# Layers 1 and 2 of a recommendation tower, moved from (layer, output) rows on partitions to samples on partitions

## The edit

U is made with samples on the partitions: each field's transposed columns are the stationary operand and the 32 columns of W1 and W2 move. Layer 0's sums are made so too (clipped columns stationary, pick0 moving). VectorE multiplies U and z by broadcasts along the free axis, 8 outputs by 16 by 16 an instruction; z is read from PSUM. ScalarE clips 256 elements of one output at a time and its accumulator output gives their sum, which is z of that layer. Layers 1 and 2 of a tile both run beside the next tile, the last part of layer 2 one tile later on ScalarE. The repeats (select), the sums by pick12, ps_sum, and the DMAs of U and z are gone; z and the dense columns are transposed once per chunk for the top layers. RING grows from 4 to 5, ZRING from 2 to 3, and the last chunk has two tiles.

```diff
-RING = 4
-ZRING = 2
-NZ = NK
+RING = 5
+ZRING = 3
+HALF = O // 2
+NZ = 4
+LAYER_AFTER = (2, 3, 8, 10)
+NIN = L * O + DENSE
...
-CHUNKS = [(0, 4), (4, 4), (8, 4), (12, 2), (14, 1), (15, 1)]
+CHUNKS = [(0, 4), (4, 4), (8, 4), (12, 2), (14, 2)]
 NCHUNK = len(CHUNKS)
-NJOBS = 7
-SHARE = 3
+NJOBS = 8
...
-        u_all = sb("u_all", [P, BANK])
-        u_sb = sb("u_sb", [P, 2, BANK])
+        u_sb = sb("u_sb", [P, 2, L - 1, O, F])
         zprods = sb("zprods", [P, ZRING, PIECE])
-        zs = sb("zs", [P, 2, P])
-        ztop = sb("ztop", [P, NB, P])
+        zt = sb("zt", [P, NB, NIN])
+        ztop = sb("ztop", [NIN, WIDE])
...
+                layer, half = i // 2, i % 2
+                if layer == 0:
+                    dve.wait_ge(u_ready, s + 1)
+                    dve.wait_ge(added, NG * (s + 1))
+                else:
+                    dve.wait_ge(z1_ready, s + 1)
                 if n >= ZRING:
-                    dve.wait_ge(zadded, n - ZRING + 1)
-                nc.vector.tensor_tensor(piece(zprods[:, n % ZRING, :]), over_f(z_bank(s, i)[:, :]),
-                                        over_g(u_sb[:, s % 2, :]), ALU.mult).then_inc(zprods_ready, 1)
+                    dve.wait_ge(zsummed, n - ZRING + 1)
+                z = ps_z[s % 2][:, O * layer:O * (layer + 1)]
+                u = u_sb[:, s % 2, layer, HALF * half:HALF * (half + 1), :]
+                into = zprods[:, n % ZRING, :].rearrange("p (o g f) -> p o g f", o=HALF, g=F)
+                nc.vector.tensor_tensor(into, z.unsqueeze(1).unsqueeze(3).to_broadcast([P, HALF, F, F]),
+                                        u.unsqueeze(2).to_broadcast([P, HALF, F, F]),
+                                        ALU.mult).then_inc(zprods_ready, 1)
...
+                for n in range(NP):
+                    if t == 0 and n == 2 * NZ:
+                        dve.wait_ge(xt_ready, NK * NC)
+                        for d in range(1, FB):
+                            inner_product(nc.vector, 0, d, 0).then_inc(first_inner_ready, 1)
                     product(t, n)
-            for s in (NB - 1, NB):
-                for i in range(NZ):
-                    layer_product(s, i)
+                    if t and n in LAYER_AFTER:
+                        layer_product(t - 1, LAYER_AFTER.index(n))
+            for i in range(NZ):
+                layer_product(LAST, i)
...
+                if s >= 2:
+                    act.wait_ge(zprods_ready, NZ * (s - 1))
+                nc.scalar.activation(u_sb[:, s % 2, :, :, :], ps_misc[:, :].rearrange("p (f l o) -> p l o f", f=F, l=2),
+                                     ACT.Copy).then_inc(u_ready, 1)
+            def layer_sum(s, i):
                 n = NZ * s + i
+                layer, half = i // 2, i % 2
                 act.wait_ge(zprods_ready, n + 1)
-                z = zprods[:, n % ZRING, :]
-                nc.scalar.activation(z, z, ACT.Relu, bias=bias12_sb[:, 0:1]).then_inc(zclip_ready, 1)
+                for m in range(HALF):
+                    o = O * layer + HALF * half + m
+                    z = zprods[:, n % ZRING, FF * m:FF * (m + 1)]
+                    last = nc.scalar.activation(z, z, ACT.Relu, bias=bias12_sb[:, o:o + 1],
+                                                accum_out=zt[:, s, O + o:O + o + 1])
+                last.then_inc(zsummed, 1)
+            def keep_z(s):
+                act.wait_ge(zsummed, NZ * s + 2)
+                nc.scalar.activation(ps_z[s % 2][:, O:2 * O], zt[:, s, O:2 * O], ACT.Copy)
+                nc.scalar.activation(zt[:, s, 0:O], ps_z[s % 2][:, 0:O], ACT.Copy).then_inc(z1_ready, 1)
...
+            for t in range(NB):
+                steps, more, jobs = t >= 1, t + 1 < NB, top_jobs(t)
+                if steps:
+                    evacuate(t, 1, 1)
                     clip(t - 1, "C")
-                if 1 <= t < NB:
-                    evacuate(t, 1, 1)
-                if steps:
-                    keep_sums(t - 1)
-                if t >= NB:
-                    for i in range(NZ):
-                        layer_clip(t - 1, i)
-                        for n, j, _ in top_jobs(t)[SHARE * i:SHARE * (i + 1)]:
-                            top(n, j)
-                    continue
                 evacuate(t, 3, 0)
                 evacuate(t, 3, 1)
-                if steps:
-                    layer_clip(t - 1, 0)
+                if t >= 2:
+                    layer_sum(t - 2, 3)
                 keep_u(t)
                 square(t)
+                if steps:
+                    layer_sum(t - 1, 0)
                 clip(t, "A")
                 if steps:
-                    layer_clip(t - 1, 1)
+                    layer_sum(t - 1, 1)
+                    keep_z(t - 1)
                 clip(t, "squares")
-                jobs = top_jobs(t)
-                first_layer = len(jobs) == 4
                 if jobs:
                     act.wait_ge(top_loaded, 16 * NTOP)
-                if first_layer:
-                    top(*jobs[0][:2])
-                    top(*jobs[1][:2])
-                if t + 1 < NB:
+                early = 3 if len(jobs) > 1 else 0
+                for n, j in jobs[:early]:
+                    top(n, j)
+                if more:
                     for k in (0, 2):
                         for c in range(NC):
                             evacuate(t + 1, k, c)
-                if steps:
-                    layer_clip(t - 1, 2)
-                if first_layer:
-                    top(*jobs[2][:2])
-                    top(*jobs[3][:2])
-                elif jobs:
-                    top(*jobs[0][:2])
+                for n, j in jobs[early:]:
+                    top(n, j)
                 clip(t, "B")
                 if steps:
-                    layer_clip(t - 1, 3)
+                    layer_sum(t - 1, 2)
                 clip(t, "inner")
-                if t + 1 < NB:
+                if more:
                     evacuate(t + 1, 1, 0)
-            keep_sums(NB + 1)
+            clip(LAST, "C")
+            layer_sum(LAST - 1, 3)
+            for n, j in top_jobs(NB):
+                top(n, j)
+            layer_sum(LAST, 0)
+            layer_sum(LAST, 1)
+            keep_z(LAST)
+            layer_sum(LAST, 2)
+            layer_sum(LAST, 3)
             for j in range(NJOBS):
...
+                if group == "A" and t >= 2:
+                    pe.wait_ge(zprods_ready, NZ * (t - 1))
                 count = {"squares": 2, "inner": 3}.get(group, FB)
                 for i in range(count):
-                    last = nc.tensor.matmul(ps_sum[0:ROWS, 0:P], pick0_sb[:], relus[:, n % RELUS, P * i:P * (i + 1)],
+                    last = nc.tensor.matmul(ps_z[t % 2][:, 0:O], relus[:, n % RELUS, P * i:P * (i + 1)], pick0_sb[:],
                                             start=(group == "A" and i == 0), stop=(group == "C" and i == count - 1))
-                    if i == count - 1:
-                        last.then_inc(added, 1)
-                    yield
-            def repeat_z(s, i):
-                if i == 0:
-                    pe.wait_ge(zs_ready, s + 1)
-                if NZ * s + i:
-                    pe.wait_ge(zprods_ready, NZ * s + (i if s < NB - 1 else 0))
-                if s == NB - 1 and i:
-                    pe.wait_ge(pair_ready, NP * NB)
-                for g in range(FB):
-                    last = nc.tensor.matmul(z_bank(s, i)[:, P * g:P * (g + 1)], select_sb[:, FB * i + g, :],
-                                            zs[:, s % 2, :], start=(g == 0), stop=(g == FB - 1),
-                                            skip_group_check=True)
-                last.then_inc(z_done, 1)
-            def add_layer(s, i, *sums):
-                n = NZ * s + i
-                pe.wait_ge(zclip_ready, n + 1)
-                beside = chain(*sums)
-                for m in range(F):
-                    x = F * i + m
-                    q = 1 + x % 3
-                    last = nc.tensor.matmul(ps_sum[ROWS * q:ROWS * (q + 1), 0:P], pick12_sb[:],
-                                            zprods[:, n % ZRING, P * m:P * (m + 1)],
-                                            start=(x < 3), stop=(x >= FB * F - 3))
-                    if q == 3:
-                        next(beside, None)
-                last.then_inc(zadded, 1)
-                for _ in beside:
-                    pass
+                last.then_inc(added, 1)
 
             def make_u(s):
                 misc_free(s, "u")
                 pe.wait_ge(xt_ready, NK * NC * (s + 1))
-                for c in range(NC):
...
-                    for j in range(NK):
-                        last = nc.tensor.matmul(ps_misc[ROWS * j:ROWS * (j + 1), :], wu_sb[:, c, :],
-                                                columns(s, j, c), start=(c == 0), stop=(c == NC - 1))
+                for f in range(F):
+                    for c in range(NC):
+                        last = nc.tensor.matmul(ps_misc[:, ROWS * f:ROWS * (f + 1)],
```

(180 more changed lines are left out.)

59 lines of the change are left out of this document (10 added, 49 removed).

## The computation

```python
# ids [2048,16]; tables of 1000 to 12500 rows of 256; W_top1 [64,512], W_top2 [512,256], W_top3 [256,1]; all float32
e = stack([tbl_f[ids[:, f]] for f in range(16)], axis=1)          # [B, F, E] = [2048, 16, 256]
xk, outs = e, []
for i in range(3):                                                # Ws [3, 16, 256], bs [3, 16]
    z = einsum('bfe,bge->bfge', e, xk).reshape(B, F * F, E)
    z = swapaxes(z, 1, 2)                                         # [B, E, F*F]
    z = einsum('bcl,oc->bol', z, Ws[i]) + bs[i][None, :, None]    # contracts E, leaves 256 pairs of fields
    z = sum(relu(z), axis=-1)                                     # [B, 16]
    outs.append(z)
    xk = broadcast_to(z[:, :, None], (B, F, E))                   # layers 1 and 2 see only z
h = concatenate([*outs, dense_ctx], axis=1)                       # [B, 64]
h = relu(h @ W_top1 + b_top1); h = relu(h @ W_top2 + b_top2)
y = h @ W_top3                                                    # [B, 1]
```

## Where the time went without the edit

| | before |
|---|---|
| time, median of 3 | 756.01 us (755.86 to 756.56) |
| profiled execution | 756.48 us, span 754.7 us |
| PE busy | 628.9 us (83%), 6768 matmuls |
| DVE busy | 585.9 us (78%), 267 instructions |
| ACT busy | 344.9 us (46%), 385 instructions |
| POOL busy | 452.2 us (60%) |
| chain that ended last | PE 58%, ACT 15%, DVE 14%, issue 9% |

### Its profile

One profiled execution on the slowest core, in us unless ns is written; L12 is line 12 of the kernel. 1 busy time (PEld: TensorE's weight loads), 2 busy tenths in 40 slices (PEclk: granted clock), 3 DMA queues, 4 the chain that ended last, 5 costly groups with the idle time before them and its releaser, 6 DMA issues.

```text
span 754.7 us, 15530 instructions
## 1 busy us (share of the span) xinstructions
PE 628.9 (83%) x6768; PEld 353.5 (47%) x6768; DVE 585.9 (78%) x267; ACT 344.9 (46%) x385; POOL 452.2 (60%) x305
## 2 busy tenths in 40 slices
PE   2699888888787898988897889989888889986666
PEld 1255454444445454545454444545444454543455
DVE  0999797979798897979796988979796979973040
ACT  1435363644445364546443463546463453523333
POOL 6788887685849586775758495866758450700000
PEclk9999899999999999999999999999999999998676
DMA  6432212122121313030212213030312200000000
GB/s 215 115 89 77 76 54 84 46 72 56 53 74 39 91 25 105 12 105 26 84 46 57 67 36 92 18 113 11 99 32 71 55 7 10 10 11 1 1 3 1
DMA packets 21999, 42.27 MB, mean 56 GB/s; under 512 B 9158, under 2 KB 11289, under 8 KB 21788
## 3 DMA queue, kind: packets, MB, share of 16 engines
q0 software_dynamic: 12288, 33.57, 15.5%
q1 hardware_dynamic: 9644, 7.70, 3.9%
HBM read 36.15 MB, written 0.01 MB: 48 GB/s over the span
## 4 chain that ended last, share of the span: by engine, by line
PE 58%; ACT 15%; DVE 14%; issue 9%; POOL 2%; DMA 1%; ACTq 0%; DVEq 0%
PE ps L503 18%; DVE prods L306 14%; PE ps L574 11%; ACT zprods L396 10%; PE ps L561 9%; PE ps L482 6%; PE ps L622 5%; PE ps L588 4%; PE ps L546 4%; PE ps L609 2%; POOL gathered L227 2%; ACT xt L350 2%; ACT relus L371 2%; ACT zs L383 1%; DVE zprods L319 1%
## 5 line engine op out<-in xcount | busy, mean ns | idle before, releaser
L306 DVE TENSOR_TENSOR prods<-ps,xt 128x2048 f32<-128x2048 f32 x192 | 429.2, 2283 | 12.4 <-ACT xt L350 10.7
L227 POOL DMA_INDIRECT gathered<-in_tbl,idx x256 | 246.7, 964 | 78.4 <-issue 74.4
L215 POOL TENSOR_TENSOR inner<-xt 128x3072 f32<-128x3072 f32 (+2 forms) x45 | 205.3, 4591 | 124.1 <-ACT xt L350 124.0
L319 DVE TENSOR_TENSOR zprods<-ps,u_sb 128x2048 f32<-128x2048 f32 x68 | 155.5, 2289 | 126.2 <-PE ps L561 107.3
L503 PE MATMUL ps<-prods,w_sb 128*32 128x512 f32 x1536 | 214.6, 608 | 16.3 <-DVE prods L306 15.4
L574 PE MATMUL ps<-zprods,pick_sb 128*32 128x128 f32 x2176 | 116.1, 299 | 64.4 <-ACT zprods L396 62.6
L350 ACT ACTIVATE xt<-ps 128x512 f32<-128x512 f32 x128 | 74.5, 595 | 198.4 <-PE ps L482 164.1
L396 ACT ACTIVATE zprods<-zprods,bias_sb 128x2048 f32<-128x2048 f32 x68 | 135.5, 1992 | 12.1 <-DVE zprods L319 12.1
L574 PEld LDWEIGHTS ps<-zprods,pick_sb 128*32 128x32 f32 x2176 | 93.2, 119 | 97.4 <-ACT zprods L396 93.2
L482 PE MATMUL ps<-ident,gathered 128*128 128x128 f32 x512 | 81.8, 290 | 24.3 <-DMA gathered<-in_tbl,idx 19.2
L482 PEld LDWEIGHTS ps<-ident,gathered 128*128 128x128 f32 x512 | 58.0, 146 | 90.9 <-issue 88.3
(11 more groups left out here) (24 smaller groups left out, 151.9 us busy)
## 6 DMA issues: line engine op xcount, KB each, us to landing
gathered<-in_tbl,idx POOLq DMA_INDIRECT x256, 2.7
u_sb<-u_all SPq DMA_DIRECT2D x128, 32.0 KB
ztop<-zs SPq DMA_DIRECT2D x109, 8.0 KB, 1.7
select_sb<-in_select SPq DMA_DIRECT2D x1, 1024.0 KB, 5.8
wt<-in_w_top SPq DMA_DIRECT2D x2, 512.0 KB, 8.3
idx<-in_ids SPq DMA_DIRECT2D x1, 128.0 KB, 2.2
ztop<-in_dense SPq DMA_DIRECT2D x1, 128.0 KB, 6.0
ident<-in_identity SPq DMA_DIRECT2D x1, 64.0 KB, 2.0
```

Of the source, the lines that this page charges most:

```text
L215: return engine.tensor_tensor(into, x[:, :, :, 0:n], x[:, :, :, P * d:P * d + n], ALU.mult)
L227: pool.indirect_dma_start(out=gathered[:, t % 2, f, :], out_offset=None, in_=tables[f], in_offset=bass.IndirectOffsetOnAxis(ap=idx[:, F * ...
L306: nc.vector.tensor_tensor(piece(prods[:, (NP * t + n) % RING, :]), over_f(x_bank(g, c)[:, :]), over_g(columns(t, f, c)), ALU.mult).then_in ...
L319: nc.vector.tensor_tensor(piece(zprods[:, n % ZRING, :]), over_f(z_bank(s, i)[:, :]), over_g(u_sb[:, s % 2, :]), ALU.mult).then_inc(zprods ...
```

## Measured

The edit cost 19.2% of the run time.

| | before | after |
|---|---|---|
| time, median | 756.26 us (755.86 to 756.56) | 901.43 us (898.18 to 904.97) |
| ratio | | 1.1921, 95% interval 1.1875 to 1.1967 |
| span of the profiled execution | 754.7 us | 900.3 us |
| mean granted TensorE clock | 0.959 | 0.788 |
| mean tile, from the first product of tile 1 to the last product | 41.2 us | 52.4 us |

The kernel became 19% slower where 7% faster was forecast. The tail shrank by 32 us, as foreseen; the mean tile grew by 11.2 us, and the start by 9 us (tile 1 begins at 62.86 us instead of 53.80).

What follows compares the result with a forecast made beforehand. The prediction took one ring of dependences, not one engine, to bound the kernel. From 756 us it took 15 for fifteen tiles and 36 for the tail, giving 705; it forecast 702 us, range 672 to 736.

Steps and rivals of the forecast that it cites:

- The tail: From the last product to the end: 83 us, with two layer steps in series, becomes 47, or 36 less.
- its sum for one tile: The new ring from a tile's first product: 27.6 us, then further stretches to 39.9, about 40.3 with top layers.
- the top layers, which it put at 0.4 us a tile: Top layers running beside a tile: raise its forecast length from 39.9 us to about 40.3.
- a ring of dependences: VectorE waits for TensorE's repeats, which wait for ScalarE: tiles took 41.2 us, though VectorE's products need 35.5.
- U at 0.12 us an instruction, 7.7 us: Making U on TensorE: 64 short matmuls, each with a full weight load, estimated at about 0.12 us, 7.7 us.
- Eight clips with sums at 0.5 us, 4 us: ScalarE's 32 small accumulating clips a tile: 0.5 us each, so four groups of 4 us.
- From the first clip to the clip of the inner products: Stretch of the tile with second group 4 us, z kept 0.4, then evacuations, third group and inner clip 8.3.
- second product to last evacuation: Early stretch of the tile's ring: second product, contraction and last evacuation, 6.5 us.
- copy and squares: Stretch of the ring after U is made: U's copy and its squares, put with two groups and a clip.
- the stretch after the inner clip: End of the tile's ring: contractions, transposes and next evacuation, 4 us.
- the sum of 705 us: Whole-kernel time: 756 less 15 us from fifteen tiles and 36 from the tail; 702 taken, as some waits may overlap.
- the other side: An accumulating clip costs 0.8 us: ring grows to 47.5 us, tail by 12, time near 825 us; slower 0.07.

## Review

### Why the prediction was wrong

The main cause of the measured outcome: the new form of U, 64 matmuls of 32 moving columns with a 128x128 weight load each, takes 9.6 to 12.3 us a tile, in the chain of waits, instead of 1.9. More than half of that is the form itself, 7.3 us at the full clock; the rest is TensorE's clock, which falls to half while they run. Put alone into the kernel before, this form raised its time from 756.7 to 919.8 us; taken out of the changed kernel, whose layers then read U in the wrong layout, it lowered 901.4 to 788.0 us. Second comes ScalarE: eight accumulating clips take 3.93 us where one whole clip took 1.99, and one whole clip in their place, with seven of the eight sums left out, gave back 91 us. With both taken out the kernel ran in 681.5 us, 75 us under the time before. The rest of the change (no repeats, no picking matmuls, fewer DMAs, no two layer steps in series in the tail) is worth those 75 us, of which the shorter tail is 42 (83.3 to 41.3) and the tiles 15 x 2.0 (41.2 to 39.2); its two new forms cost 220.

The forecast failed in two terms of its sum for one tile: U's time, for which it left the clock as it was, and the top layers, which it put at 0.4 us a tile. Mean tile by VectorE's products, in us; no top layers run beside the first kind (tiles 1 to 4, in the two kernels of the old layout 1 to 5), and they run beside the second (up to tile 14):

| kernel | without top layers | with top layers |
|---|---|---|
| before | 40.9 | 41.8 |
| before, with the new form of U | 51.5 | 52.4 |
| changed | 47.7 | 55.0 |
| changed, U by the old matmuls | 40.5 | 48.1 |
| changed, U with four times the columns | 42.8 | 51.0 |
| changed, whole clips | 40.7 | 49.6 |
| changed, squares clipped first | 48.0 | 52.2 |
| changed, old U and whole clips | 36.5 | 40.6 |

Point by point:

- That the kernel is bound by a ring of dependences and not by an engine was right before and after. VectorE needs 35.5 us a tile; tiles took 41.2 in the mean and then 52.4.
- U at 0.12 us an instruction, 7.7 us: this term failed. It took 11.97 us in tile 8 (0.187 each) and 11.3 in the mean, since the clock was taken to stay as it was. With the moving operand made four times as wide, so that TensorE had more to do, the clock held at 1.00, U took 7.30 us, and the time fell by 62 us. The figure of 7.7 was right for the full clock.
- Eight clips with sums at 0.5 us, 4 us: right, 3.93 us. The danger was looked for in their price, which held, and not in the clock.
- From the first clip to the clip of the inner products the forecast had 12.7 us (the second group 4, z kept 0.4, then "evacuations, third group and inner clip 8.3"), and 0.4 a tile for top layers. In tile 8 the trace has 20.3, from 449.47 to 469.81; in the four tiles without top layers it has 14.6 to 16.1, in the ten with them 20.1 to 29.6. This was the larger failure. The step followed ScalarE alone. Between the two clips TensorE has a queue of its own in program order; in tile 8 that is sums, a wait of 3.6 us for the clip of the squares, top layer, four contractions, transposes and sums, partly at half clock; only at 464.7 was the next clip's input there. The top layers, which added 0.8 us to a tile before, added 7.4 to each of ten tiles, some 70 us more than forecast. With the clip of the squares put first, 30 us came back, all of it in those tiles, and the difference fell to 4.2; with U's old form alone it stayed at 7.7, so U is not its cause. What the rest of it is was not tried.
- The other terms held: second product to last evacuation 6.8 us for 6.5, copy and squares 4.2 for 4.4, the stretch after the inner clip 4.0 for 4. In tile 8, U has 4.3 us too many, the stretch between the clips 7.6 and the rest 0.2, so 12 us; fifteen times that, 180 us, with 9 us at the start (U's 12 us stands in tile 0 as well) and 4 in the tail, make up nearly all of the difference between the sum of 705 us and the 901 measured.
- The tail, without the two layer steps in series, 47 us instead of 83: right in kind, 51.3 us.
- The way in which the time would end on the other side was named as a dear accumulating clip. The outcome was slower, but by another road.

With U's old matmuls the mean tile became 7.0 us shorter, though U itself became 9.4 shorter: a group of sums of 3.9 us, hidden beside U before, then stood on the ring in its place. All that this kernel (788.0 us) still lost against the one before lay in the tiles with top layers, 48.1 against 41.8 us; the others took 40.5 against 40.9.

### What to carry to other kernels

A matmul that loads 128x128 weights for 32 columns cost here as much as one that loads them for 128 (269 against 276 ns at the full clock), and a run of 64 of them took the clock from what stood behind it too: count instructions and moving columns, and read the granted clock in the stretch, before swapping the stationary and the moving operand. When a ring of waits is summed up, walk each stretch on every engine that works in it in program order, and take the longest, not the one whose work is changed. Work that hides beside a slow step is part of the ring as soon as the step becomes fast, so price two suspects together as well as one by one. And split the tiles by what runs beside them before a mean is used: work that cost nearly nothing beside one ring (0.8 us a tile) cost 7.4 beside the next.

### What the runs showed of the hardware that was not expected

- The granted clock fell to 0.5 during the narrow matmuls, with TensorE busy for all of the time, in two kernels: in the changed one about 2 us into them (428.8 to 440.8 us, 0.51 from 430.8 on), in the one before with the new form of U to a mean of 0.64 over them (428.6 to 439.7 us) and 0.50 behind them. The Trainium skill, TensorE: Matmul & The Clock Gate, section "What's actually happening", sets the half clock to idleness and the full clock to activity; by the wait of 3.43 us ahead of the slow stretch in the run with four times the columns the trace agrees, but the fall inside U it does not explain, for there was no idle time in the rows. The measurement decides.
- More columns per weight load were faster outright: 7.30 us for U instead of 11.97, 839.8 us for the kernel instead of 901.4, with the granted clock at 1.00 throughout U.
- Each accumulating clip brings a second ScalarE instruction, the read of the accumulator, 190 ns long; back to back a pair took 0.49 us, and eight pairs 3.93 us for 2048 elements a partition, against 1.99 us for one clip.
